# Routed mixture: TensorE takes the blocks in pairs, with rows prepared one pair further ahead

**Profiler page.** How to read it: one execution, slowest core, us unless ns; L and a number is a source line. 1 busy time by engine, 2 the same in 40 slices (tenths; PEclk the granted TensorE clock), 3 DMA queues, 4 the chain that set the end, 5 groups by cost and what they waited for, 6 DMA issues and landing times. The chain is left out here.

```text
span 2300.7 us, 40418 instructions
## 1 busy us (share of the span) xinstructions
PE 2132.5 (93%) x14879; PEld 1545.8 (67%) x14879; DVE 1309.8 (57%) x2393; ACT 928.3 (40%) x1673; POOL 990.1 (43%) x858
## 2 busy tenths in 40 slices
PE   7989999798999998889999999778989999989999
PEld 7658877577888887643333333276767777758888
DVE  4753677647787878553333333587852666653333
ACT  2422222335454544336666665225533332332221
POOL 2524565546666655316666665355523101002221
PEclk9999999899999999999999999989999999989999
DMA  3011100221111110477666888731021001001110
GB/s 131 35 60 46 42 29 11 69 69 56 60 55 56 56 56 28 152 262 173 143 145 145 224 226 247 222 95 36 2 79 46 28 15 55 1 28 55 55 55 32
DMA packets 56975, 194.39 MB, mean 84 GB/s; under 512 B 8293, under 2 KB 8549, under 8 KB 49893
## 3 DMA queue, kind: packets, MB, share of 16 engines
q1 hardware_dynamic: 36724, 147.45, 18.4%
q0 software_dynamic: 17280, 38.94, 8.7%
q10 hardware_dynamic: 2784, 5.51, 0.7%
HBM read 158.71 MB, written 33.16 MB: 83 GB/s over the span
## 5 line engine op out<-in xcount | busy, mean ns | idle before, releaser
L2445 PE MATMUL bank<-m_ring,m_bT 128*64 x576 | 264.6, 602 | 0.7 <-issue 0.7
L2447 PE MATMUL bank<-m_upper,m_bT 128*64 128x512 f32 x576 | 264.6, 602 | 0.0
L2368 DVE SCALAR_TENSOR_TENSOR m_prod<-bank,m_slot_rows,m_silu 64x256 f32<-64x256 f32 x144 | 69.6, 484 | 265.4 <-ACT m_silu L2119 262.8
L2445 PEld LDWEIGHTS bank<-m_ring,m_bT 128*64 128x64 f32 x576 | 73.4, 137 | 138.0 <-issue 138.0
L2091 POOL DMA_INDIRECT m_sum<-m_yb,m_idx x72 | 102.9, 1429 | 131.4 <-DVE m_yb L2379 110.9
L1083 ACT ACTIVATE y_att_p_rows<-bank,y_att_n_top 112x375 f32<-112x375 f32 x128 | 71.7, 573 | 184.3 <-DVE y_att_n_top L1129 184.3
L2171 ACT ACTIVATE m_upper<-m_ring 128x1024 f32 x144 | 143.5, 1046 | 2.9 <-issue 2.4
L2473 PE MATMUL bank<-m_ring,m_aT 128*64 x288 | 135.4, 592 | 0.7 <-DVE m_aT L2385 0.7
L2475 PE MATMUL bank<-m_upper,m_aT 128*64 128x512 f32 x288 | 135.4, 592 | 0.0
L333 PE MATMUL bank<-f_lead_hi,f_w_hi 128*128 128x448 f32 x288 | 111.8, 388 | 14.0 <-POOL f_w_lo L1601 4.3
L2177 ACT ACTIVATE m_upper<-m_ring 128x1024 f32 x72 | 76.2, 1058 | 99.5 <-PE bank L2475 99.5
(11 more groups left out here) (484 smaller groups left out, 6234.9 us busy)
## 6 DMA issues: line engine op xcount, KB each, us to landing
m_ring<-in_m_w SPq DMA_DIRECT2D x32, 1536.0 KB, 7.8
f_lead_raw<-in_f_wq SPq DMA_DIRECT2D x64, 256.0 KB, 2.6
z_raw<-in_z_w SPq DMA_DIRECT2D x7, 1536.0 KB, 6.5
f_att_wo_raw<-in_f_wo SPq DMA_DIRECT2D x16, 512.0 KB, 4.0
m_sum<-m_slot_rows SPq DMA_DIRECT2D x4, 2048.0 KB, 17.6
x_c_raw<-in_ctxT SPq DMA_DIRECT2D x8, 752.0 KB, 10.5
y_c_raw<-in_ctxT SPq DMA_DIRECT2D x8, 752.0 KB, 10.7
a_raw<-in_a_wqk SPq DMA_DIRECT2D x8, 256.0 KB, 2.7
```

Source lines behind the costliest of these rows:

```text
L2445: pe.matmul(ps_gu[u % 2][0:HP, :], bT[:, n % 2, k, 0:HP], ring[:, bass.ds(slot + at, D)], start=(k == 0), stop=(k == KC - 1))
L2447: o = pe.matmul(ps_gu[u % 2][HP:P, :], bT[:, n % 2, k, HP:P], upper[:, n % 2, at:at + D], start=(k == 0), stop=(k == KC - 1))
```

**Starting point.**

- measured time: 2305.6 us, median of 3
- profiled execution: 2302.51 us, its span 2300.7 us
- mean granted TensorE clock: 0.973
- TensorE busy over the span: 2132.5 us (93%)
- blocks of the mixture: gate and up matmuls start from 1019.8 to 1465.4 us
- gate and up, each line: 576 matmuls, 264.6 us busy
- down, each line: 288 matmuls, 135.4 us busy
- gather of a block's rows on GpSimd: 72, mean 1010 ns
- addition of a half to the sums on GpSimd: 72 of 1429 ns and 72 of 1405 ns
- load of one expert's weights, issue to landing: 7.8 us, 1536 KB

**Task.**

```python
t = h.reshape(-1, H)                          # 896 tokens, 512 features
router_scores = jax.nn.sigmoid(t @ Wr)
_, idx = jax.lax.top_k(router_scores + expert_bias[None, :], TOPK)
w = jnp.take_along_axis(router_scores, idx, axis=1)
w = w / jnp.sum(w, axis=-1, keepdims=True)
wfull = jnp.zeros((T, E), jnp.float32).at[jnp.arange(T)[:, None], idx].set(w)
g = jnp.einsum('th,ehi->tei', t, Wg)          # Wg, Wu: 32 x 512 x 256
u = jnp.einsum('th,ehi->tei', t, Wu)
act = jax.nn.silu(g) * u
moe = jnp.einsum('tei,te,eih->th', act, wfull, Wd)
shared = jax.nn.silu(t @ Wsg) * (t @ Wsu) @ Wsd
return resid + (moe + shared).reshape(B, S, H)
```

**Patch.** TensorE's turn becomes one of two blocks: gate and up of n and n+1, down of n-2 and n-1, transposes of the rows of n+4 and n+5, transposes of the products of n and n+1. Four blocks of rows are gathered and turned before the first block, and there are six row buffers. GpSimd's turn is two gathers, for n+4 and n+5, and then the additions of n-2 and n-1. VectorE makes both products, copies both down results and then both turned products in one instruction. ScalarE copies the upper gate and up weights of block n+2 after the silu of n, and the upper down weights of n and n+1 at the end of the pair; the semaphore of these copies is split into two. Behind the last pair, gate and up of a shared tile come ahead of the last two downs.

```diff
 NBC = NBLK + NBLK % 2
 NHC = 2 * NBC
 RT = 3 * P
-NR = 4
+NR = 6
 TAIL = 10
 RING = 5
 FRONT = 5
...
              "list", "idx"))
         (gu_done, silu_done, prod_done, at_done, aT_done, dn_done, add_done) = map(sem, (
             "gu", "silu", "prod", "at", "aT", "dn", "add"))
-        (bt_done, bT_done, yb_done, upper_done) = map(sem, ("bt", "bT", "yb", "upper"))
+        (bt_done, bT_done, yb_done, upper_gate, upper_down) = map(sem, ("bt", "bT", "yb", "upper_gate", "upper_down"))
         (tab_step, rank_mm, tab_mm, tabs_done, ob_done, row_done, first_sum, total_sum) = map(sem, (
             "tab_step", "rank_mm", "tab_mm", "tabs", "ob", "row", "first_sum", "total_sum"))
         block = ctx.enter_context(nc.Block())
...
             pool.wait_ge(tail_set, 16)
             pool.wait_ge(share_set, 16)
             pool.wait_ge(sums_set, 64)
-            for n in range(3):
+            for n in range(4):
                 gather(n)
-            for n in range(NBLK):
-                if n + 3 < NBLK:
-                    gather(n + 3)
+            for n in range(0, NBLK, 2):
+                for ahead in (n + 4, n + 5):
+                    if ahead < NBLK:
+                        gather(ahead)
                 if n:
+                    scatter(n - 2)
                     scatter(n - 1)
+            scatter(NBLK - 2)
             scatter(NBLK - 1)
 
         @block.scalar
...
                 act.wait_ge(ring_in, rank * 16 + 16)
                 return slot
 
-            def copy_upper_gate(n, slot):
+            def copy_upper_gate(n):
                 if n >= 2:
                     act.wait_ge(gu_done, FRONT + n - 1)
                 for i in range(2):
-                    act.activation(upper[:, n % 2, i * KC * EI:(i + 1) * KC * EI], ring[:, bass.ds(slot + i * KC * EI, KC * EI)],
-                                   ACT.Copy).then_inc(upper_done, 1)
-
-            def copy_upper_down(n, slot):
+                    act.activation(upper[:, n % 2, i * KC * EI:(i + 1) * KC * EI],
+                                   ring[:, bass.ds(slots[n] + i * KC * EI, KC * EI)], ACT.Copy).then_inc(upper_gate, 1)
+
+            def copy_upper_down(n):
                 if n >= 2:
                     act.wait_ge(dn_done, FRONT + n - 1)
-                act.activation(upper[:, n % 2, 2 * KC * EI:EW], ring[:, bass.ds(slot + 2 * KC * EI, NC * D)],
-                               ACT.Copy).then_inc(upper_done, 1)
+                act.activation(upper[:, n % 2, 2 * KC * EI:EW], ring[:, bass.ds(slots[n] + 2 * KC * EI, NC * D)],
+                               ACT.Copy).then_inc(upper_down, 1)
 
             def load_odd():
                 act.wait_ge(x_done, NT)
...
             collect_a(3)
             act.wait_ge(tabs_done, 4)
             act.wait_ge(list_done, NT)
-            slot = upper_slot(0)
-            copy_upper_gate(0, slot)
+            slots = {0: upper_slot(0)}
+            copy_upper_gate(0)
             collect_a(4)
-            copy_upper_down(0, slot)
-            slot = upper_slot(1)
-            copy_upper_gate(1, slot)
+            slots[1] = upper_slot(1)
+            copy_upper_gate(1)
             collect_rows(0)
             collect_rows(1)
-            copy_upper_down(1, slot)
-            for n in range(NBLK):
-                if 1 <= n < NBLK - 1:
-                    slot = upper_slot(n + 1)
-                    copy_upper_gate(n + 1, slot)
-                silu_of(FRONT + n)
-                if 1 <= n < NBLK - 1:
-                    copy_upper_down(n + 1, slot)
-                if n + 2 < NBLK:
-                    collect_rows(n + 2)
+            for n in range(0, NBLK, 2):
+                for now in (n, n + 1):
+                    silu_of(FRONT + now)
+                    if now + 2 < NBLK:
+                        slots[now + 2] = upper_slot(now + 2)
+                        copy_upper_gate(now + 2)
+                        collect_rows(now + 2)
+                copy_upper_down(n)
+                copy_upper_down(n + 1)
                 if n == NBLK - TAIL + 2:
                     load_odd()
             silu_of(unit_of(FRONT))
...
                     dve.wait_ge(summed[2 * at + 1], 16 * pairs_in(at, n - 1))
                 dve.tensor_copy(yb[:, n % 2, :], ps_d[(FRONT + n) % 2][:, :]).then_inc(yb_done, 1)
 
-            def collect_block(n):
+            def collect_pair(n):
                 u = FRONT + n
-                dve.wait_ge(at_done, u + 1)
-                dve.wait_ge(dn_done, u - 1)
-                dve.tensor_copy(aT[:, u % 2], ps_a[:, u % 2 * EI:(u % 2 + 1) * EI].rearrange("p (c s) -> p c s", c=NC)
-                                ).then_inc(aT_done, 1)
+                dve.wait_ge(at_done, u + 2)
+                dve.wait_ge(dn_done, u)
+                dve.tensor_copy(aT[:, :, :, :], ps_a[:, :].rearrange("p (u c s) -> p u c s", u=2, c=NC)).then_inc(aT_done, 2)
 
             def add_odd(b):
                 dve.wait_ge(odd_in, 32)
...
                 dve.wait_ge(odd_first, b + 1)
                 dve.tensor_tensor(x[:, b, :], x[:, b, :], x2[:, b, :], ALU.add).then_inc(odd_done, 1)
 
-            for n in range(NBLK):
+            for n in range(0, NBLK, 2):
                 prod_block(n)
+                prod_block(n + 1)
                 if n:
+                    collect_y(n - 2)
                     collect_y(n - 1)
-                collect_block(n)
-                if n >= NBLK - 3:
-                    for b in range(3 * (n - NBLK + 3), min(3 * (n - NBLK + 3) + 3, NT)):
+                collect_pair(n)
+                if n >= NBLK - 4:
+                    for b in range(3) if n == NBLK - 4 else range(3, NT):
                         add_odd(b)
             def add_first(b):
                 dve.wait_ge(add_done, b + 1)
...
                 dve.wait_ge(total_sum, b + 1)
                 dve.bn_stats(g.stats[:, b, :], x[:, b, :])
 
+            collect_y(NBLK - 2)
             collect_y(NBLK - 1)
             prod_shared(5)
             prod_shared(6)
...
             def gate_up_halves(n, slot):
                 u = FRONT + n
                 pe.wait_ge(prod_done, u - 1)
-                pe.wait_ge(upper_done, 3 * n + 2)
+                pe.wait_ge(upper_gate, 2 * n + 2)
                 for k in range(KC):
                     at = 2 * EI * k
                     pe.matmul(ps_gu[u % 2][0:HP, :], bT[:, n % 2, k, 0:HP], ring[:, bass.ds(slot + at, D)],
...
             def down_halves(n, slot):
                 u = FRONT + n
                 down_waits(u)
-                pe.wait_ge(upper_done, 3 * n + 3)
+                pe.wait_ge(upper_down, n + 1)
                 for c in range(NC):
                     at = 2 * KC * EI + c * D
                     pe.matmul(ps_d[u % 2][0:HP, :], aT[:, u % 2, c, 0:HP], ring[:, bass.ds(slot + at, D)],
...
 
             pe.wait_ge(tabs_done, 4)
             pe.wait_ge(etab_done, 1)
-            turn_rows(0)
-            turn_rows(1)
+            for n in range(4):
+                turn_rows(n)
+
             def slot_of(n):
                 rank = pe.value_load(rtab[0:1, 2 * n:2 * n + 1], min_val=0, max_val=E_MOE - 1)
                 return pe.snap(rank % RING * EW), pe.snap(rank * 16 + 16)
 
-            slot, loaded = slot_of(0)
-            for n in range(NBLK):
-                pe.wait_ge(ring_in, loaded)
-                pe.wait_ge(bT_done, n + 1)
-                gate_up_halves(n, slot)
-                if n + 1 < NBLK:
-                    slot_next, loaded = slot_of(n + 1)
+            slots = {0: slot_of(0), 1: slot_of(1)}
+            for n in range(0, NBLK, 2):
+                for now in (n, n + 1):
+                    slot, loaded = slots[now]
+                    pe.wait_ge(ring_in, loaded)
+                    pe.wait_ge(bT_done, now + 1)
+                    gate_up_halves(now, slot)
+                    if now + 2 < NBLK:
+                        slots[now + 2] = slot_of(now + 2)
                 if n:
-                    down_halves(n - 1, slot_before)
-                if n + 2 < NBLK:
-                    turn_rows(n + 2)
+                    down_halves(n - 2, slots[n - 2][0])
+                    down_halves(n - 1, slots[n - 1][0])
+                for ahead in (n + 4, n + 5):
+                    if ahead < NBLK:
+                        turn_rows(ahead)
                 turn_a(FRONT + n)
-                slot_before, slot = slot, slot_next
-            down_halves(NBLK - 1, slot_before)
+                turn_a(FRONT + n + 1)
             shared_up(FRONT)
+            down_halves(NBLK - 2, slots[NBLK - 2][0])
+            down_halves(NBLK - 1, slots[NBLK - 1][0])
             for b in range(FRONT, NT):
                 if b + 1 < NT:
                     shared_up(b + 1)
```

More of the change, by code:

```diff
@@ L1966, in moe @@
         one_blk = sb("one_blk", [P, 4, TOPK, NBC], F32R)
+        assert NBLK % 2 == 0
         assert 4 * TOPK * (P + NBC) >= 2 * EW
```

**After the run.** Slower: a run takes 1.4% more time than it did.

| | before | after |
|---|---|---|
| measured time, median | 2304.98 us | 2335.01 us |
| ratio to before | | 1.0142, interval 1.0125 to 1.0159 |
| profiled execution (its span) | 2302.51 us (2300.7 us) | 2339.32 us (2337.5 us) |
| mean granted TensorE clock | 0.973 | 0.963 |

The account below looks back on a forecast made before the run. The prediction took TensorE to bound the kernel through most of the mixture. Its terms, -8 + 4 + 1.5 + 7 - 7 - 3, summed to about -5 us, giving 2300.5 us with a range of 2290 to 2313 us.

Parts of the forecast that it names:

- Fewer changes between half tiles and whole ones: TensorE's turns in the mixture: pairs halve the changes of tile, about 0.11 us a block, 8 us less over 72 blocks.
- Gathers that come late: GpSimd's turn in mid-stage: gathers start 5.6 and 4.8 us ahead, some pairs wait 1 to 2 us, about 4 us more.
- the other way that the forecast named: Gathers late by 1 to 2 us in most pairs, later chain keeping its spacing: 2312 us; slower given 0.27.
- The start: Start of the mixture: rows of block 5 wait for ScalarE's copy behind the second silu, 1 to 2 us more.
- the later down: End of the mixture: down comes two gate-and-up units later, so the chain of additions starts 7 us later.
- the 10 us set against it: End of the mixture: about 7 us of waits for the last gathers go, and the last turns close up by 3 us.
- The 7 us of waits that were to go: End of the mixture: last gathers no longer queued behind the chain, so TensorE's waits for them go, about 7 us less.
- the last turns close up: End of the mixture: the last turns were to move closer together, about 3 us less.

**Why the prediction was wrong.**

Forecast were about 5 us less, 2300.5 us; measured were 33 us more (ratio 1.0142). The main cause: TensorE waits for rows, because the new order leaves too little time for what prepares them. The gathers start only about 5 us before TensorE wants their rows, and ScalarE's copy of turned rows stands behind a copy that waits for the ring of weights (five slots, into which the experts' weights are loaded in turn). With the gathers started one pair earlier in eight buffers, 19 of the 33 us went (2320.4 us, ratio to the kernel before 1.0058); with the two copies swapped alone, 13 us (2326.9 us, 1.0086); with both, and a start that turns only two blocks of rows ahead, 36 us (2303.6 us, 0.9987, no slower than before).

- **Fewer changes between half tiles and whole ones: right, and slightly too small.** Forecast were 8 us over the stage. Without a wait a pair takes 11.91 us against 2 x 6.105 us, so 10.8 us over 36 pairs; 0.24 of the 0.30 us of a pair lie in the gap between down and gate and up. That the change of tile is the reason is argued from this gap; no run separates it.
- **Gathers that come late, forecast as 4 us: this term was mis-sized by a factor of four to five.** The schedule was right to 0.1 us in mid-stage: leads of 5.6 and 4.8 us were forecast, 5.63 and 4.8 us measured. The step that failed is from the lead to the cost. A median landing of 3.7 us says nothing of how often the lead is missed; single landings took up to 8.6 us from 1030 to 1450 us, and 9.6 us behind that. Seven waits of 1.4 to 4.6 us made 16.9 us behind the start-up. They struck only five turns of 36, so the other way that the forecast named, waits of 1 to 2 us in most pairs (2312 us), did not come either: the waits were fewer and longer. Each can also cost clock, for which the forecast had no term: behind the wait of 2.21 us the granted clock fell from 1.00 to 0.50 and the next matmuls ran 0.85 us apart, so that the kernel lost 4.0 us there. Started one pair earlier, the gathers landed as slowly as ever (at least 3.3, in the median 3.7, at most 8.4 us), and behind the start-up TensorE waited for none; that gave 19.4 us.
- **A wait for the ring that the forecast did not have.** Downs come later, so slots of the ring come free later: the load that block 47 needs started 18.5 us later than before, where silu of block 45 was only 6.3 us late. ScalarE also comes to its copy sooner, right behind the silu of block 45 and not, as before, 3.3 us after the start of that silu. Here ScalarE waited 8.8 us for the load; the copy of turned rows was queued behind it, and TensorE stood for 7.87 us, 10.6 us with the low clock after it. With the rows' copy ahead, TensorE waited 3.09 us, at gate and up itself: so some 3 of the 7.87 us are the ring's own lateness, and the rest was order in ScalarE's queue. The swap also shortens a wait at the start, from 2.82 to 0.48 us.
- **The start, forecast as 1 to 2 us, cost 8.2 us by block 5.** This is so although the profiled execution entered the stage 1.0 us earlier than the one of the kernel before. TensorE waited 3.65 and 0.95 us for the third and fourth gather before its first product, and 2.82 us for ScalarE's copy behind the second silu; only this last wait had been forecast. Gate and up of block 0 ran at the lower clock for six matmul pairs (granted clock 0.50 from 1025 to 1031 us).
- **The end: the later down was forecast at 7 us, and that part was about right; the 10 us set against it did not come.** The last ten blocks are added into one sum, each addition waiting for the one before it. In the profiled executions silu of block 62, the first of them, is 23.4 us late and its down 32.7 us, so 9.3 us from the later down. With down, and the copies and additions that hang on it, moved one turn later in the kernel before and no pairs, the kernel took 6.0 us more (1.4 to 10.8). The 7 us of waits that were to go did not: the gathers of the last two blocks still stand behind two additions of the chain on GpSimd, and TensorE waited 4.59 us for one. Nor did the last turns close up, which was forecast at 3 us: the chain lost another 5 us, from 32.7 us behind to 37.4 us, some 3.4 us of it where the addition of block 66 waited for a down that the late gathers held up.

Put together, in us of the profiled executions: 8 from the start, 4 + 11 + 5 + 2 from waits up to block 59 with their clock, less 9 won by the pairs up to there and 1 that the kernel before lost itself, make 20 to 21 at block 63. With 2.5 by which the first block of a pair stands later than its second, 9 from the later down and 5 in the chain, that is 37.

On the clock: behind the waits of 2.21, 7.87 and 4.59 us (the last with another of 1.98 us behind it) the granted clock was 0.50, which is the lower of its two levels (1.2 against 2.4 GHz), with 0.85 to 0.91 us between matmul pairs; then it was back at 0.99 to 1.00, with 0.43 us. The Trainium skill, "TensorE: Matmul & The Clock Gate", section "Loop structure matters more than you think", says that matmuls issued behind a long wait for a DMA run with the clock dropped to half. The trace agrees at these three waits, of which the second reached TensorE through ScalarE's copy, but not at every one: behind one of 1.93 us the granted clock stayed at 1.00.

What stays open is the end. In the profiled execution with all three edits, silu of block 62 was level with the kernel before and its down 9.2 us late, as in the kernel after, so the later down cost the same there; that execution ended 10.5 us behind the one of the kernel before, having entered the stage 3.2 us later. Over ten launches, however, this kernel stands 3 us below the one before (0 to 6 us). The profiled execution, 2313.1 us, was the longest of the ten, and no trace shows where the shorter ones are faster. So what the later down costs at the end is the least certain term: 9.3 us by the traces, 6.0 us (1.4 to 10.8) by the times of the kernel without pairs.

**What to carry to other kernels.**

When turns are merged, an in-order queue issues its work in bursts: work out for each transfer how long before its use it now starts, and hold that against the longest landings in the trace, not against the median; one more pair of buffers was worth 19 us here. In an in-order engine, put the copy that waits for nothing ahead of the one that may wait for a load: that swap was worth 13 us. A deeper pipeline was free in mid-stage here and was paid once, where the last results go through a serial chain.

**What the runs showed of the hardware.**

A short wait of TensorE can cost more than its length. In the mixture of the kernel after, 29 recorded products of the lower halves took over 0.7 us, against 5 in the kernel before, and were together 12.8 us longer than at 0.59 us each, against 2.2 us. Whether a wait has this price is not settled by its length alone: one of 2.21 us had it (4.0 us lost in all), one of 1.93 us had not (2.1 us lost), and in the kernel with ScalarE's two copies swapped one of 3.09 us had not either: the granted clock behind it was 1.00, and the product pairs came 0.43 us apart. In the kernel with the swap, the earlier gathers and the shorter start the same wait, 3.08 us, was followed by a granted clock of 0.57 over 3.5 us and pairs 0.85 to 0.90 us apart.
